# Bilinear sampling by matrix products: steps of 8 source rows by 14 columns for one block, with loads in long runs

## The chip, the cores and the metric

The kernel runs on one core of a Trainium2 chip. The metric is the device time of one execution in microseconds (us): 2909.47 us as the median of three runs before the change. TensorE is called PE, VectorE DVE, ScalarE ACT, GpSimd POOL and SyncE SP. SP and ACT both issue loads and stores to memory here, each through a queue of its own that is worked through in order; POOL issues some stores.

## The reference, cut to what matters

Two layers with residual sums over an input of 2 images, 512 channels, 64 by 64 pixels, float32. Layer 0 is a deformable convolution (16 groups of 32 channels, 9 points); layer 1 is a set of ordinary convolutions with permuted output rows. The change touches only the middle of layer 0:

```python
xproj = inp @ in_w + in_b                        # 512 channels per pixel
...                                              # depthwise 3x3, LayerNorm, GELU -> x1
offset = x1 @ off_w + off_b                      # per pixel, group and point: 2 numbers
mask = softmax((x1 @ mask_w + mask_b).reshape(N, H, W, G, P), -1)
out = _dcnv3_core(xproj, offset, mask)           # per group: 9 bilinear samples, weighted by mask
out = out @ out_w + out_b                        # projection
x = x + transpose(out)                           # residual
```

## The kernel before

For each image the kernel first computes `xproj` and stores it in memory (`proj_d`, one row of 512 floats for each pixel, with a border of 3). It also turns offsets and masks into a table in memory, `cell_d`: for each output pixel and group a window of 7 by 7 weights, which say how much of each of the 49 source pixels around it goes into the sum. `cell_d` is laid out by source row, so that a sampling step reads the weights ("masks" below) of some source pixels for all the output pixels that they reach. What lies farther off than the window goes by another path, which these inputs do not take.

The **sampling stage** then is a chain of matrix products. An image is worked off in 8 **units** (2 halves of 32 output rows times 4 quarters of 16 columns, so 512 output pixels). The four PSUM banks `ps[:, 0..3]` hold the sums of a unit, each for four groups of 32 channels. In a unit, `sample` (L1162) runs 8 steps. Step k takes KROWS = 5 source rows of KCOLS = 22 columns, 110 partitions, and for each of the 16 groups multiplies the sources `p_ring` (110 x 32) by the masks `w_ring` (110 x up to 176 output pixels of both blocks of 8 columns). Step 0 first clears each bank with one matmul of 512 columns (L1174), which waits for `s_ready`, the copy of that bank of the unit before to SBUF by ACT (the eviction, L893). After step 1 all four projections of the unit before (`project_sampled`, L1152; the 16 + 48 matmuls at L1148) run in one piece. DVE adds each to the residual (L1636), and when that is done it gives the bank free for the next projection.

The loads of a unit are issued in a fixed order on two engines:

- `load_weights` (L391 to L400): one DMA for each source row of a step and each block, 14 partitions with up to 7 separate runs of 128 floats (512 bytes). SP issues those of block 0, ACT those of block 1, 38 each per unit.
- `load_sources` (L402 to L409): SP alone, 10 DMAs per unit, each a source row of 22 partitions for 4 steps, in runs of 2 KB.

`w_ring` has 4 slots, `slot_free` (L417) makes the loads of step k wait until step k - 4 has been worked off. ACT's order within a unit is: its mask loads, a wait until the projections of the unit before are done, and then the four evictions as PE finishes the banks. Its loads for the next unit stand behind these evictions. SP does not evict, and so its loads can run ahead as slots come free.

Before the sampling stage begins, while the last masks are being computed, the sources and the masks of the first four steps are loaded already ("early" loads, L564, L567 and after in program order, on SP and ACT). Then, after a barrier (L380), SP loads half of the residual image (L567), both store the last masks (`store_cells`, L432), and only then the other loads of unit 0 follow. During the stage POOL and at its end SP and ACT store finished columns (`store_x1`, L443) to `mid_d`, in runs of 64 bytes at the end.

Of the kernel before, what the change touches and what calls it, by code (L numbers as in the profile page):

```python
# [33 lines left out]
ROWS = 8  # L34
# [30 lines left out]
KROWS, KCOLS = 5, QUARTER + WIN - 1  # L65
KSTEPS = 8
KWIN = KROWS + WIN - 1
REACHED = BLOCK + WIN - 1
W_TILE = 2 * KWIN * BLOCK * GROUPS
W_SLOTS = 4  # L70
# [104 lines left out]
def conv_preact_program(nc, x, chan, in_w, in_b, wom, bom, out_w, w31, wmain_o, w33_o, w1_o, wa_o,  # L175
                        bn, fuse, score, score_col, consts, out):
    with ExitStack() as ctx:
# [10 lines left out]
        proj_d = dram("proj_d", [PROWS, PCOLS, C])  # L188
# [90 lines left out]
        fill_out, w_zero = sem("fill_out"), sem("w_zero")  # L279
# [6 lines left out]
        w_in = [sem(f"w_in{k}") for k in range(W_SLOTS)]  # L286
# [33 lines left out]
        def after_far(per_step, count):  # L320
# [12 lines left out]
        (w_ring, p_ring, _, out_w_sb, s_buf) = views(  # L333
            [W_SLOTS, 2, KWIN, BLOCK * GROUPS], [KSTEPS, C], [13824], [CT, C], [CT, PX])
        assert W_SLOTS * W_TILE + KSTEPS * C == 15360
# [30 lines left out]

        W_DMAS = [2 * source_rows(k) for k in range(KSTEPS)]

# [22 lines left out]
        def load_weights(eng, h, q, k, block):  # L391

            slot = k % W_SLOTS
            for r in range(source_rows(k)):
                lo, hi = rows_of(k, r)
                src = bass.AP(tensor=cell_d.tensor,
                              offset=h * (HALF * W_R) + q * (2 * BLOCK * W_X) + ((KROWS * k + r) * W_R + block * (BLOCK * W_X) + lo * W_I + (WIN - 1) * W_J),
                              ap=[[W_X - W_J, REACHED], [W_I, hi - lo], [1, BLOCK * GROUPS]])
                at = r * KCOLS + block * BLOCK
                eng.dma_start(w_ring[at:at + REACHED, slot, block, r + lo:r + hi, :], src).then_inc(w_in[slot], 16)  # L400

        def load_sources(eng, h, q, part):  # L402

            for r in range(KROWS):
                steps = [k for k in range(4 * part, 4 * part + 4) if r < source_rows(k)]
                src = bass.AP(tensor=proj_d.tensor,
                              offset=h * (HALF * PCOLS * C) + q * (QUARTER * C) + (KROWS * 4 * part + r) * (PCOLS * C),
                              ap=[[C, KCOLS], [KROWS * PCOLS * C, len(steps)], [1, C]])
                eng.dma_start(p_ring[r * KCOLS:(r + 1) * KCOLS, steps[0]:steps[0] + len(steps), :], src).then_inc(p_in[part], 16)  # L409

        def w_needed(done, k):

            slot = k % W_SLOTS
            per = 16 * (W_DMAS[slot] + W_DMAS[slot + W_SLOTS])
            return done * per + 16 * (W_DMAS[slot] + (W_DMAS[k] if k >= W_SLOTS else 0))

        def slot_free(eng, done, k, wait):  # L417

            if k >= W_SLOTS:
                wait(eng, step_done, done * (KSTEPS - 1) + (k - W_SLOTS + 1))  # L420
            elif k == W_SLOTS - 1:
                wait(eng, bank_done, done * CT)
            else:
                wait(eng, step_done, done * (KSTEPS - 1) + (k + W_SLOTS + 1 - (KSTEPS - 1)))
# [32 lines left out]
        def _(sp):  # L457
# [24 lines left out]
            for r in (*range(BEFORE), *range(SIDE + BEFORE, PROWS)):  # L482
                sp.dma_start(proj_d[r], zeros[0:PCOLS, 0:C]).then_inc(zero_out, 16)
            for x0 in (0, SIDE + BEFORE):
                for col in range(BEFORE):
                    sp.dma_start(proj_d[BEFORE:SIDE + BEFORE, x0 + col], zeros[0:SIDE, 0:C]).then_inc(zero_out, 16)
# [20 lines left out]
            for n in range(IMAGES):  # L507
# [17 lines left out]
                def store_projection(c, cg):  # L525
                    for k in range(TILES):

                        sp.wait_ge(xp_sb, cg * TILES + (k + 1 + 2))
                        for r in range(2):
                            dst = bass.AP(tensor=proj_d.tensor, offset=c * (ROWS * PCOLS * C) + ((BEFORE + 2 * k + r) * PCOLS + BEFORE) * C,  # L530
                                          ap=[[C, SIDE], [1, C]])
                            sp.dma_start(dst, xp[r * SIDE:(r + 1) * SIDE, k % 2, :]).then_inc(xp_out[k % 2], 16)
# [21 lines left out]
                for part in range(2):  # L554
                    load_sources(sp, 0, 0, part)
                sp.dma_start(out_w_sb, out_w.rearrange("(t p) o -> p t o", p=P)).then_inc(outw_in, 16)
                sp.wait_ge(cell_out, led(CELLS_OUT * (n * (CHUNKS - 1) + CHUNKS // 2)))
                sp.wait_ge(w_zero, n + 1)
                for k in range(W_SLOTS):
                    load_weights(sp, 0, 0, k, 0)  # L560
# [9 lines left out]
                def unit_loads(h, q, first, done):  # L570
                    for k in range(first, KSTEPS):
                        if k == 0:
                            sp.wait_ge(step_done, done * (KSTEPS - 1) + (4 - (KSTEPS - 1)))
                            load_sources(sp, h, q, 0)
                        if k == 4 and first == 0:
                            sp.wait_ge(bank_done, done * CT)
                            load_sources(sp, h, q, 1)
                        slot_free(sp, done, k, waits)
                        load_weights(sp, h, q, k, 0)

                unit_loads(0, 0, W_SLOTS, n * UNITS_S)
                with sp.Fori(1, QUARTERS) as q:
                    unit_loads(0, q, 0, q + n * UNITS_S)
# [1410 lines left out]
```

## Time and profile before

| what | value |
|---|---|
| runs before | 2904.66, 2909.47 and 2920.64 us, median 2909.47 |
| profiled execution | 2910.91 us, its span 2909.1 us |
| mean granted clock of TensorE over the span | 0.869 of full speed |
| busy: PE, DVE, ACT, POOL | 74%, 56%, 20%, 12% of the span |
| sampling stage, image 0 | from 770 to 1159 us |
| sampling stage, image 1 | from 2156 to 2541 us |

How to read it: times in the rows are microseconds from the start of the span. The busy shares are means over stages with different limits; in the masks' stage before the sampling (about 190 to 770 us) DVE sets the pace, in the two layers' projections and convolutions it is PE. The change acts in the two sampling stages, some 774 us together, and so the views are taken there.

### The profile page before, as it was taken

Reading aid. Unit: us, or ns where it says so; the run is one execution under the profiler, and the core shown is the slowest. Engines: PE = TensorE matmul, PEld = TensorE weight load, DVE = VectorE, ACT = ScalarE, POOL = GpSimd, SP = SyncE. Lnnn points to the kernel's source line nnn. Section 1 sums busy time; section 2 is a strip of 40 time slices with the busy share of each in tenths; the row PEclk is TensorE's granted clock in tenths of the full one; section 3 lists DMA queues with packets and bytes.
Section 4 is the critical chain, followed back from the end, with each engine's and each line's share of the span. In section 5 each row is a group of like instructions: output and inputs, shape, how many; then the busy total and the mean of one; then the engine's idle time right before and its main releaser. Section 6 shows DMA issues by size and latency. Waiting matters only on the chain.

```text
span 2909.1 us, 31449 instructions
## 1 busy us (share of the span) xinstructions
PE 2155.7 (74%) x9514; PEld 1158.8 (40%) x9514; DVE 1624.3 (56%) x1950; ACT 571.6 (20%) x641; POOL 360.7 (12%) x311
## 2 busy tenths in 40 slices
PE   2778888887147687798875887888714878779887
PEld 1733333333023333386462333333302333338746
DVE  7527998898401111758283699988850111175815
ACT  0213333334000000200112333333310000020011
POOL 0020000000200000314013000000020000031412
PEclk9879899998568888899997999999956888989999
DMA  9241554445897776402161132233389766640211
GB/s 279 102 147 30 111 113 102 98 98 98 165 139 130 146 122 115 141 29 95 56 144 44 31 52 49 49 51 54 54 156 146 136 137 130 116 141 30 92 47 47
DMA packets 624222, 292.51 MB, mean 101 GB/s; under 512 B 466979, under 2 KB 572451, under 8 KB 620425
## 3 DMA queue, kind: packets, MB, share of 16 engines
q1 hardware_dynamic: 507065, 205.93, 33.0%
q0 software_dynamic: 16400, 57.16, 7.3%
q10 hardware_dynamic: 100672, 28.38, 6.7%
q8 instruction: 43, 0.70, 0.1%
q14 instruction: 42, 0.34, 0.0%
HBM read 190.83 MB, written 129.41 MB: 110 GB/s over the span
## 4 chain that ended last, share of the span: by engine, by line
PE 45%; DVE 25%; issue 12%; DMA 6%; SPq 4%; ACT 3%; ACTq 2%; POOL 1%; DVEq 0%; POOLq 0%
PE ps L1272 10%; PE ps L1248 8%; PE ps L1148 8%; PE ps L1133 7%; PE ps L1177 7%; DVE R L1594 5%; DMA R<-cell_d 4%; DVE R L1589 3%; ACTq L400 2%; SPq L567 2%; SPq L432 2%; DVE R L1582 2%; DVE R L1531 2%; DVE R L1552 1%; ACT R L851 1%
## 5 line engine op out<-in xcount | busy, mean ns | idle before, releaser
L1636 DVE SCALAR_TENSOR_TENSOR H<-ps,chan_sb,H 128x512 f32 x64 | 48.2, 753 | 673.4 <-PE ps L1148 673.4
L1272 PE MATMUL ps<-R 128*128 128x256 f32 x1728 | 378.9, 381 | 22.6 <-DVEq L1783 22.6
L1177 PE MATMUL ps<-R 110*32 110x176 f32 (+4 forms) x4096 | 278.8, 435 | 125.0 <-DMA R<-cell_d 124.9
L1272 PEld LDWEIGHTS ps<-R 128*128 128x128 f32 x1728 | 329.7, 191 | 72.8 <-DVEq L1783 23.8
L1133 PE MATMUL ps<-R 128*128 128x432 f32 x512 | 216.9, 587 | 99.5 <-ACT R L851 99.5
L1097 PE MATMUL ps<-H,R 128*128 (+1 forms) x576 | 254.5, 601 | 34.2 <-POOL R L667 34.2
L1248 PE MATMUL ps<-H,R 128*128 x512 | 230.8, 612 | 55.1 <-issue 29.3
L1589 DVE TENSOR_TENSOR R<-R 128x1600 f32<-128x1600 f32 x144 | 261.2, 1823 | 4.4
L1594 DVE TENSOR_TENSOR R<-R 128x1600 f32<-128x1600 f32 x144 | 262.0, 1820 | 0.5
L1177 PEld LDWEIGHTS ps<-R 110*32 110x32 f32 (+1 forms) x4096 | 150.3, 135 | 265.7 <-DMA R<-cell_d 131.3
L1121 PE MATMUL ps<-R 128*128 128x512 f32 x512 | 235.2, 602 | 0.0
L1148 PE MATMUL ps<-R 128*128 128x512 f32 x512 | 228.7, 605 | 3.3 <-ACT R L893 3.3
L1112 PE MATMUL ps<-R,K 128*128 128x512 f32 x256 | 142.8, 722 | 69.9 <-ACT R L834 69.9
L1174 PE MATMUL ps<-K,H 1*128 1x512 bf16 x64 | 38.6, 603 | 209.8 <-DMA R<-cell_d 107.0
L1133 PEld LDWEIGHTS ps<-R 128*128 128x128 f32 x512 | 108.2, 215 | 210.3 <-ACT R L851 112.8
L893 ACT ACTIVATE R<-ps 128x512 f32<-128x512 f32 x64 | 33.0, 603 | 782.4 <-PE ps L1177 782.4
L1097 PEld LDWEIGHTS ps<-H,R 128*128 128x128 f32 x576 | 110.4, 192 | 172.6 <-issue 172.6
L1248 PEld LDWEIGHTS ps<-H,R 128*128 128x128 f32 x512 | 99.3, 195 | 184.2 <-issue 184.2
L1531 DVE SCALAR_TENSOR_TENSOR R<-H,chan_sb,R 128x512 f32<-128x512 f32 x256 | 172.2, 751 | 0.0
L1148 PEld LDWEIGHTS ps<-R 128*128 128x128 f32 x512 | 98.2, 195 | 128.3 <-issue 124.6
L1121 PEld LDWEIGHTS ps<-R 128*128 128x128 f32 x512 | 93.4, 190 | 135.9 <-issue 135.9
L707 POOL DMA_INDIRECT out<-R,jobidx x64 | 77.4, 1209 | 439.5 <-DVEq L1851 362.1
(192 smaller groups left out, 2098.3 us busy)
## 6 DMA issues: line engine op xcount, KB each, us to landing
cell_d<-zero_d SPq DMA_DIRECT2D x18, 1568.0 KB, 11.7
cell_d<-R SPq DMA_DIRECT2D x420, 56.0 KB, 3.2
R<-proj_d SPq DMA_DIRECT2D x128, 176.0 KB
R<-cell_d SPq DMA_DIRECT2D x416, 49.0 KB
R<-cell_d ACTq DMA_DIRECT2D x416, 49.0 KB
proj_d<-R SPq DMA_DIRECT2D x134, 128.0 KB, 2.2
H<-in_x SPq DMA_DIRECT2D x8, 2048.0 KB, 22.2
om_d<-R SPq DMA_DIRECT2D x16, 864.0 KB, 3.5
```

What stands on the lines that cost most here:

```text
L707: pool.indirect_dma_start(out=out, out_offset=bass.IndirectOffsetOnAxis(ap=jobidx[:, slot, n:n + 1], axis=0), in_=rbuf[:, slot, :], in_off ...
L1097: ins = pe.matmul(ps[:, DW_BANKS[t], :], dwd[:, t, tap, :], H4[:, t, bass.ds(c * ROWS + tap // 3, ROWS), tap % 3:tap % 3 + SIDE], start=(t ...
L1112: ins = pe.matmul(ps[:, bank, 0:PX], mean_w, src[:, t, :], start=(t == 0), stop=(t == CT - 1))
L1121: pe.matmul(bank, hc[:, t, k * P:(k + 1) * P], in_w_sb[:, t, :], start=(t == 0), stop=False)
L1133: ins = pe.matmul(om_bank(k), y[:, t, k * P:(k + 1) * P], wom_sb[:, t, :], start=(t == 0), stop=(t == CT - 1))
L1148: ins = pe.matmul(ps[:, 4 + o, :], out_w_sb[:, t, o * P:(o + 1) * P], s_buf[:, t, :], start=(t == 0), stop=(t == CT - 1))
L1177: ins = pe.matmul(ps[j * GC:(j + 1) * GC, ct, :].rearrange("p (b f) -> p b f", b=2)[:, :, lo * BLOCK:hi * BLOCK], p_ring[0:rows, k, g * GC ...
L1248: ins = pe.matmul(ps[:, 2 * s + m, :], w, src[:, t, bass.ds(row + ky, ROWS), kx:kx + SIDE], start=(q == 0), stop=(q == len(ts) - 1))
L1272: ins = pe.matmul(ps[:, a % 4, half * QPX:(half + 1) * QPX], u[:, at:at + P], v[:, t, :, kx:kx + SIDE], start=(k == 0), stop=(k == 3 * til ...
L1531: ins = dve.scalar_tensor_tensor(out=dst, in0=src, scalar=w, in1=dst, op0=ALU.mult, op1=ALU.add)
L1589: chain.did(dve.tensor_tensor(prod[:, q % 2], tx, u, ALU.mult))
L1594: return dve.tensor_tensor(acc, acc, prod[:, q % 2], ALU.add)
```

## The change

A step now takes 8 source rows by 14 columns (112 partitions) for one block of 8 output columns. A unit is 2 blocks of 5 steps, so 10 steps (`STEPS_S`); there are five slots, one for each k (`w_slot`: three in `w_early`, two in `w_late`). A slot keeps its masks with the strides of `cell_d`, so that a source row of a step is one run per partition, up to 1472 floats (5888 bytes), with the columns of the other block's outputs in it, which no product uses. `proj_d` is laid out as [row mod 8][column][row div 8][channel], so that one source row of all 5 steps is one run of 2560 floats (10 KB) on 14 partitions. Both kinds of load are shared by row: SP issues rows 0 to 3, ACT rows 4 to 7, 48 and 44 DMAs per unit. The projections of the unit before are spread: one after each of the steps 1, 3, 5 and 7. Early loads are 3 steps of block 0 only. The late slots lie where other buffers were, and are cleared after the barrier by DVE and POOL (`late_zero`).

The diff, cut to its core:

```diff
-KROWS, KCOLS = 5, QUARTER + WIN - 1
-KSTEPS = 8
+KROWS, KCOLS = 8, BLOCK + WIN - 1
+KSTEPS = 5
...
-W_SLOTS = 4
+BLOCKS = QUARTER // BLOCK
+W_TILE = KWIN * W_I
+EARLY = 3
+STEPS_S = BLOCKS * KSTEPS
...
-        proj_d = dram("proj_d", [PROWS, PCOLS, C])
+        proj_d = dram("proj_d", [KROWS, PCOLS, PSTEPS, C])
...
+        MINE = {"sp": range(0, 4), "act": range(4, KROWS)}
+
+        def load_weights(eng, rows, h, q, block, k):
+
+            for r in rows:
+                if r < source_rows(k):
+                    lo, hi = rows_of(k, r)
+                    size = (hi - lo - 1) * W_I + BLOCK * GROUPS
...
+                                  ap=[[W_X - W_J, KCOLS], [1, size]])
+                    at = (r + lo) * W_I
+                    eng.dma_start(w_slot[k][r * KCOLS:(r + 1) * KCOLS, at:at + size], src).then_inc(w_in[k], 16)
...
+        def load_sources(eng, rows, h, q, block):
+
+            for r in rows:
+                steps = sum(r < source_rows(k) for k in range(KSTEPS))
...
+                              ap=[[P_X, KCOLS], [1, steps * C]])
...
+        def unit_loads(eng, rows, wait, h, q, done, first):
+
+            for block in range(BLOCKS):
+                if not first:
+                    if block:
+                        wait(eng, bank_done, done * CT)
+                    else:
+                        wait(eng, step_done, done * (STEPS_S - 1) + (KSTEPS - (STEPS_S - 1)))
+                    load_sources(eng, rows, h, q, block)
+                for k in range(KSTEPS):
+                    if block:
+                        wait(eng, step_done, done * (STEPS_S - 1) + (k + 1))
+                    elif k < first:
+                        continue
+                    elif first:
+                        wait(eng, late_zero[k - EARLY], done // UNITS_S + 1)
+                    elif k == KSTEPS - 1:
+                        wait(eng, bank_done, done * CT)
+                    else:
+                        wait(eng, step_done, done * (STEPS_S - 1) + (KSTEPS + k + 1 - (STEPS_S - 1)))
+                    load_weights(eng, rows, h, q, block, k)
...
                 def unit(h, q, first, done):
-                    for k in range(first, KSTEPS):
-                        slot_free(act, done, k, held)
-                        load_weights(act, h, q, k, 1)
+                    unit_loads(act, MINE["act"], held, h, q, done, first)
                     held(act, o_ps, done * CT + CT)
...
-                    for k in range(KSTEPS):
-                        pe.wait_ge(w_in[k % W_SLOTS], w_needed(done, k))
-                        if k % 4 == 0:
-                            pe.wait_ge(p_in[k // 4], done * (16 * KROWS) + 16 * KROWS)
+                    for s in range(STEPS_S):
+                        b, k = s // KSTEPS, s % KSTEPS
+                        pe.wait_ge(w_in[k], (done * BLOCKS + (b + 1)) * (16 * source_rows(k)))
+                        if k == 0:
+                            pe.wait_ge(p_in[b], done * (16 * KROWS) + 16 * KROWS)
...
-                        if not first and k == 1:
-                            for o in range(CT):
-                                project_sampled(o, done)
+                        if not first and s in (1, 3, 5, 7):
+                            project_sampled(s // 2, done)
```

How it moves instructions. On **PE**, the loop over the units, from the first step to behind the projections; L1177 is the sampling matmul and L1148 the projection of before, L1174 the clearing of a bank. Before:

```order
L1174 MATMUL ps<-K,H 128x512
L1177 MATMUL ps<-R 32x2x40 x4
L1177 MATMUL ps<-R 32x2x80 x16
L1156 REGISTER_ALU
L1148 MATMUL ps<-R 128x512 x4
...
L1148 MATMUL ps<-R 128x512 x8
L1177 MATMUL ps<-R 32x2x88 x16
```

And of the change, where L1177 is the clearing, L1180 the sampling matmul and L1150 the projection:

```order
L1177 MATMUL ps<-K,H 128x512
L1180 MATMUL ps<-R 32x64 x4
L1180 MATMUL ps<-R 32x112 x16
L1158 REGISTER_ALU
L1150 MATMUL ps<-R 128x512 x4
L1180 MATMUL ps<-R 32x112 x32
L1158 REGISTER_ALU
L1150 MATMUL ps<-R 128x512 x4
L1168 REGISTER_ALU
L1180 MATMUL ps<-R 32x48 x16
```

The matmuls of a step are narrower (64, 112 or 48 columns instead of 80, 160, 176, 128 or 48), and the four projections no longer stand together behind step 1.

On **ACT**, the place behind the evictions, where the loads of the next unit begin. Before (the eviction is L893, a mask load L400):

```order
L893 ACTIVATE R<-ps 128x2x32x8 x4
L897 UNCONDITIONAL_BRANCH
L897 ISA
L400 ISA
L400 DMA R<-cell_d 14x128
L400 ISA
L400 DMA R<-cell_d 14x2x128
```

And of the change (the eviction is L895, a source load L414, a mask load L405):

```order
L903 UNCONDITIONAL_BRANCH
L903 ISA
L414 ISA
L414 DMA R<-proj_d 14x2560
...
L414 DMA R<-proj_d 14x2048
L414 ISA
L414 DMA R<-proj_d 14x2048
L377 REGISTER_ALU
L405 ISA
L405 DMA R<-cell_d 14x1024
L405 ISA
L405 DMA R<-cell_d 14x1248
```

Four source loads now stand ahead of ACT's first mask load of a unit, and a mask load is one run per partition.

## Rows read from the trace of the kernel before

**Rows 1.** Waits by engine and line (us in total, times, longest).
```profile
PE ps L1177 <- DMA R<-cell_d: 124.9, 10, 48.3
PE ps L1174 <- DMA R<-cell_d: 107.0, 14, 10.4
```
**Rows 2.** Windows: from:to, us, busy us of each engine, PE clock, DMA share, GB/s.
```profile
770.00:1159.00 389.00, 268.70 (x2338) 127.45 (x2338) 45.80 (x64) 16.52 (x32) 20.35 (x12) 0.81 0.80 137
2156.00:2541.00 385.00, 267.92 (x2338) 127.73 (x2338) 45.78 (x64) 16.52 (x32) 20.40 (x12) 0.82 0.77 139
```
**Rows 3.** Timeline of PE: one unit's end, the next one's beginning.
```profile
865.73 12.84 PE L1177 MATMUL ps<-R 110*32 110x176 f32 x192
887.23 0.60 PE L1174 MATMUL ps<-K,H 1*128 1x512 bf16 x1 [8.66 <-DMA R<-cell_d]
887.76 0.50 PE L1177 MATMUL ps<-R 110*32 110x80 f32 x8
...
893.43 14.00 PE L1148 MATMUL ps<-R 128*128 128x512 f32 x32
```
**Rows 4.** Timeline of ACT over the same stretch.
```profile
878.08 1.58 ACT L893 ACTIVATE R<-ps 128x512 f32<-128x512 f32 x3 [38.94 <-PE ps L1177]
879.28 0.33 ACTq L400 DMA_DIRECT2D R<-cell_d  x1
879.53 0.62 ACT L893 ACTIVATE R<-ps 128x512 f32<-128x512 f32 x1
879.77 16.60 ACTq L400 DMA_DIRECT2D R<-cell_d  x29
```
**Rows 5.** Chain that ended last: pieces of such units (start, us).
```profile
881.29 5.73 DMA R<-cell_d
...
907.43 13.13 PE ps L1177 x176
...
964.72 3.36 DMA R<-cell_d
```
**Rows 6.** Timeline of PE: end of unit 0's sampling and of unit 7's, both images.
```profile
829.63 7.92 PE L1177 MATMUL ps<-R 110*32 110x176 f32 x128 [48.22 <-DMA R<-cell_d]
...
1139.31 2.87 PE L1177 MATMUL ps<-R 110*32 110x128 f32 x64 [4.66 <-DMA R<-cell_d]
...
2215.60 7.96 PE L1177 MATMUL ps<-R 110*32 110x176 f32 x128 [48.27 <-DMA R<-cell_d]
...
2521.33 2.81 PE L1177 MATMUL ps<-R 110*32 110x128 f32 x64 [4.49 <-DMA R<-cell_d]
```
**Rows 7.** Windows: what loads moved (columns as in rows 2).
```profile
731.00:735.00 4.00, 0.00 (x0) 0.00 (x0) 0.82 (x1) 3.07 (x1) 2.79 (x2) 0.50 0.70 183
742.00:744.00 2.00, 0.00 (x0) 0.00 (x0) 1.97 (x2) 0.00 (x0) 2.00 (x1) 0.50 0.66 249
749.00:754.00 5.00, 0.00 (x0) 0.00 (x0) 4.93 (x4) 0.00 (x0) 0.00 (x0) 0.50 1.09 133
874.00:904.00 30.00, 21.34 (x185) 10.43 (x178) 2.89 (x4) 2.07 (x4) 0.00 (x0) 0.83 0.93 148
```
**Rows 8.** Timeline of SP: what it issued in these windows and for unit 0.
```profile
729.40 4.45 SPq L409 DMA_DIRECT2D R<-proj_d  x10
733.90 0.39 SPq L556 DMA_DIRECT2D R<-in_out_w  x1
744.43 8.75 SPq L400 DMA_DIRECT2D R<-cell_d  x20
...
825.15 8.06 SPq L400 DMA_DIRECT2D R<-cell_d  x18
```
**Rows 9.** Timeline of POOL: its last stores of finished columns of image 0.
```profile
1125.62 3.36 POOL L443 DMA_DIRECT2D mid_d<-H  x2 [112.46 <-DVE H L1636]
1140.22 3.37 POOL L443 DMA_DIRECT2D mid_d<-H  x2 [11.24 <-issue]
```
**Rows 10.** Chain that ended last: the end of image 0's stage.
```profile
1159.22 16.32 DMA mid_d<-H
```

More of the change, by code:

```diff
@@ L285, in conv_preact_program @@
         p_in = [sem(f"p_in{k}") for k in range(2)]
-        w_in = [sem(f"w_in{k}") for k in range(W_SLOTS)]
+        w_in = [sem(f"w_in{k}") for k in range(KSTEPS)]
         step_done, bank_done = sem("step_done"), sem("bank_done")
@@ L389, in map_rows @@
             return [H4[:, t, 1 + h * HALF:1 + (h + 1) * HALF, 1:SIDE + 1] for t in range(CT)]
[L391 to L400, printed above, removed]
@@ L411, in w_needed @@
[L411 to L424, printed above, removed]
+        MINE = {"sp": range(0, 4), "act": range(4, KROWS)}
@@ new lines, in load_sources @@
+        def load_sources(eng, rows, h, q, block):
+            for r in rows:
+                steps = sum(r < source_rows(k) for k in range(KSTEPS))
+                src = bass.AP(tensor=proj_d.tensor,
+                              offset=h * (HALF // KROWS * C) + q * (QUARTER * P_X) + (r * P_RHO + block * (BLOCK * P_X)),
+                              ap=[[P_X, KCOLS], [1, steps * C]])
+                eng.dma_start(p_ring[r * KCOLS:(r + 1) * KCOLS, block, 0:steps, :].rearrange("p k c -> p (k c)"), src).then_inc(p_in[block], 16)
@@ L553, in _ @@
                 sp.wait_ge(om_ready, led((n + 1) * CHUNKS))
-                for part in range(2):
-                    load_sources(sp, 0, 0, part)
+                for b in range(BLOCKS):
+                    load_sources(sp, range(KROWS), 0, 0, b)
                 sp.dma_start(out_w_sb, out_w.rearrange("(t p) o -> p t o", p=P)).then_inc(outw_in, 16)
-                sp.wait_ge(cell_out, led(CELLS_OUT * (n * (CHUNKS - 1) + CHUNKS // 2)))
+                sp.wait_ge(cell_out, led(CELLS_OUT * (n * (CHUNKS - 1) + CHUNKS // 2 + 1)))
                 sp.wait_ge(w_zero, n + 1)
-                for k in range(W_SLOTS):
-                    load_weights(sp, 0, 0, k, 0)
+                for k in range(EARLY):
+                    load_weights(sp, MINE["sp"], 0, 0, 0, k)
                 store_offsets(CHUNKS - 1, (n + 1) * CHUNKS - 1)
@@ L568, in _ @@
                 store_cells(sp, CHUNKS - 1, range(TILES // 2), cell_last)
-                def unit_loads(h, q, first, done):
-                    for k in range(first, KSTEPS):
[L572 to L581, printed above, removed]
+                unit_loads(sp, MINE["sp"], waits, 0, 0, n * UNITS_S, EARLY)
                 with sp.Fori(1, QUARTERS) as q:
-                    unit_loads(0, q, 0, q + n * UNITS_S)
+                    unit_loads(sp, MINE["sp"], waits, 0, q, q + n * UNITS_S, 0)
                 sp.wait_ge(cell_out, led(CELLS_OUT * (n + 1) * (CHUNKS - 1)))
@@ L876, in _ @@
                 cells(CHUNKS - 1, n * CHUNKS + CHUNKS - 1, True)
-                act.wait_ge(cell_out, led(CELLS_OUT * (n * (CHUNKS - 1) + CHUNKS // 2)))
+                act.wait_ge(cell_out, led(CELLS_OUT * (n * (CHUNKS - 1) + CHUNKS // 2 + 1)))
                 act.wait_ge(w_zero, n + 1)
-                for k in range(W_SLOTS):
-                    load_weights(act, 0, 0, k, 1)
+                for k in range(EARLY):
+                    load_weights(act, MINE["act"], 0, 0, 0, k)
                 barrier(act, ph(n, PH_CELLS))
@@ L894, in unit @@
                                        ps[:, ct, :].rearrange("p (b r q) -> p b r q", b=2, q=BLOCK), ACT.Copy).then_inc(s_ready, 1)
-                unit(0, 0, W_SLOTS, n * UNITS_S)
+                unit(0, 0, EARLY, n * UNITS_S)
                 with act.Fori(1, QUARTERS) as q:
```

63 lines of the change are left out of this document (31 added, 32 removed).

## The prediction

> **What bounds the kernel now.** I read the list of waits first, then the windows of the two stages that the change touches, then the timelines of PE and ACT around one change of units, and last the chain that ended last.
>
> The list of waits shows PE waiting for sources and masks (`R<-cell_d`): 14 times at the clearing matmul, 107.0 us in all, and 10 times at a sampling matmul, 124.9 us, of which two waits of 48 us are the stages' beginnings [rows 1, 6]. In the two stages, 389 and 385 us long, PE is busy for 269 and 268 us, and the loads move 137 to 139 GB/s on the average [rows 2]. So a stage is a chain of PE work with one wait at each of 14 changes of units (7 per image).
>
> The timelines show what that wait is. PE ends a unit at 865.73 + 12.84 = 878.57 and starts the next at 887.23, 8.66 us later; the mean of the 14 is 107.0 / 14 = 7.6 [rows 1, 3]. ACT copies the banks out as PE ends them and only then issues its mask loads of the next unit: the first at 879.28, 0.7 us after PE's end, and 29 more in 16.60, so 0.57 us each [rows 4]. Five of these loads must land before PE can begin, and the chain shows exactly such a landing, 5.73 us, as the piece that ended last; its shortest of that kind is 3.36 us [rows 5]. SP's own loads run ahead of this. **The wait is ACT's: eviction, issue, landing.** The loads issued there, and the bytes before them, set the price of the change.
>
> **The change part by part.**
>
> *PE.* Step 0 and 1 of a unit took 893.43 - 887.23 = 6.2 us, the projections 13.93 and steps 2 to 7 13.13 us, 33.3 in all [rows 3, 5]. Steps 2 to 7 are 4 x 176 + 128 + 48 = 880 columns for each of 16 groups, so 14.9 ns a column. Now two blocks of 64 + 3 x 112 + 48 = 448 columns are done, 896 instead of 1120. Step 0 needs 4 times a clearing of 0.53 us and (0.44 us for 80 columns [rows 3]) 0.36 us for 64, that is 3.6. The other 832 columns cost 12.4, the projections 13.9 as before, and three more changes between sampling and projection some 0.4, an estimate from the 0.1 us by which pieces overlap or miss in [rows 3]. Sum 30.3 us: **3.0 us less per unit**, all of it on the path.
>
> *The wait.* ACT has eight loads to issue ahead of PE's step 0 instead of five: four of sources (143, 143, 115 and 115 KB, 516 together) and four of masks (57, 70, 82 and 82 KB, 292 together). SP's share of these is freed earlier, by steps 4 and 5 of the unit before, and so is out of the way. But at PE's end SP is let go for the masks of steps 3 and 4 (330 and 204 KB) and the sources of block 1 (573 KB). So 0.81 MB of ACT's and 1.1 MB of SP's, 1.91 MB, start together behind the last matmul. The lower bound counts issue alone: 0.7, eight loads at the fastest rate seen, 8.75 / 20 = 0.44 us [rows 8], and the shortest landing, 3.36: 7.6 us, as long as now. Bytes set the rest. No row shows loads of 14 partitions with runs of 6 to 10 KB. The nearest are: the sources of before, 22 partitions in 2 KB runs, at 183 GB/s; out_w, 128 partitions in 2 KB runs, at 249; masks on both queues, 14 partitions in 512 byte runs, at 133 [rows 7, 8]. The 1.91 MB take 10.4, 7.7 and 14.4 us at these rates. To this I add 1.9 us in which little flows: the 0.7 before ACT's first load and 1.2, chosen as a third of the shortest landing. That gives 12.2, 9.6 and 16.3 us. **I take 12.2**: run length goes up, which speaks for 183 or more, but the reach of a load falls from 22 partitions to 14, which speaks against 249. The period of a unit is then 30.3 + 12.2 = 42.5 us; it was (304.6 + 300.6) / 14 = 43.2, from the end of unit 0 to the end of unit 7 in both images (837.55 to 1142.18 and 2223.56 to 2524.14 [rows 6]).
>
> *Bytes over a whole unit.* Masks grow from 3.21 to 5.21 MB, since a run now carries the other block's columns too; sources from 1.71 to 2.18 MB, since the columns at the seam are loaded twice: 4.92 to 7.39 MB. At 183 GB/s that is 40.4 us, just under 42.5, so it hides; at 148, the rate around such a change of units before [rows 7], it is 50 us, and then it is the bound. This cover is thin.
>
> The Trainium skill, page "SBUF — State Buffer", section "Door 1: The DMA port swizzle (why `[64,N]` ≈ `[32,N]`)", says that the bandwidth of a DMA depends on how many of the 16 ports its partitions reach, and gives 104 GB/s as measured for 16 partitions. By that a unit's 7.39 MB in loads of 14 partitions would take 71 us, and the time would be some 3328 us (an estimate from that page); two queues that reach different ports could do better. The trace does not confirm the figure as a limit for both queues together: two of them with 14 partitions each moved 133 GB/s at 512 byte runs [rows 7].
>
> *Inside a unit.* The slots are five instead of four, so a load may start a whole block before it is needed. SP issues 48 loads, ACT 44, at 0.44 to 0.57 us some 21 to 27 us out of 42: no bound.
>
> *Unit 0.* At 825.15 SP, done with the stores of the last masks, issues 18 loads in 8.06 us, and PE ends at 837.55 [rows 6, 8]. Now 28 loads wait there, 8 for the rest of block 0 and 20 for block 1, 12.5 us: PE ends about 4 us later, **+4 per image**. The clearing of the late slots by DVE and POOL comes right after the barrier, more than 50 us ahead; it hides there.
>
> *Stores.* POOL's two last pairs of stores were begun at 1125.62 and 1140.22 and are 64 byte runs; SP's and ACT's last stores ended the stage, 16.32 us from 1159.22 [rows 9, 10]. The first of POOL's pairs waits for the projection of an earlier unit, which now ends in step 7 instead of behind step 1, some 15 to 20 us later. POOL's stores then overlap SP's and ACT's last ones by about 8 us, and all go to the same memory: **+7 per image**, bounded by 0 (they fit side by side) and 14. The same stores met loads in the middle of the stage before and I leave 3 us per image for that, where the old sums held more.
>
> **The sum**, against the profiled execution of 2910.91: 14 periods P instead of 605.2 us, 2 x 3 for the stores in the middle, 2 x 4 and 2 x 7: 2910.9 + 14 P - 577.2. With P = 42.5: 2928.7. That execution was 1.4 us above the median of the runs, so against the median **2927 us**, 0.6% slower. No change is at P = 41.2. A measurement of this kernel can tell about 0.5%, 14.5 us, from no change, so it is faster below 2895 (P under 40.2) and slower above 2924 (P over 42.3).
>
> **The rivals.**
>
> *My forecast*: P from 40.7 to 44.5, so 2902 to 2955, where the rate behind the last matmul lies between 220 and 150 GB/s. Chance 0.40.
>
> *Loads become the bound all through a unit.* Long runs give no more rate than short ones, because a load of 14 partitions can't take in more; PE then waits inside the units too. P is 7.39 MB by the rate: 50 us at 148 GB/s (3032 us), 55.6 at 133 (3111). For it: the masks' 133 GB/s with the DMA engines' share at 1.09, full, and the 183 of 22 partitions. Against it: at 512 bytes a run, the fullness may be that of many small pieces. The range is P 44.5 to 56, 2955 to 3116. Chance 0.25.
>
> *Long runs pay, and the kernel is faster.* The mechanism is the same wait behind the last matmul: if the 1.91 MB go at 249 GB/s or more, it is 7.6 to 10 us. It decides at P = 40.2, so a wait of 9.9 us and a rate of 240 GB/s. For it: out_w's 249 GB/s with the engines' share at only 0.66, and two queues that fill different partitions. Against it: out_w reached 128 partitions. At 249, P is 39.9 (2891); at the bound by issue P is 37.9 (2863). Range 2863 to 2902. Chance 0.35, of which about five sixths below 2895.
>
> *The runs are not long in fact*, since they are cut in pieces on the way: then the rates are those of the second case, and its chance includes this. The number of packets of the page's queue table would show it.
>
> **How the numbers follow.** Of my own case two fifths lie under 2924, 0.16 the same and 0.24 slower. The slow case gives 0.25 slower. The fast case gives 0.29 faster and 0.06 the same. So faster 0.29, same 0.22, slower 0.49. The range reaches down to 2864, where hardly anything is left out, and up to 3050 (P = 51.3), which leaves out the upper two fifths of the slow case, 0.10. Within it the likeliest case has its own range, 2902 to 2955.
>
> **What would show it.** In PE's timeline the piece from the first clearing to the end of a unit should be about 30.3 us, with four single projections of 3.5 us; if PE has waits within it, the loads are the bound. The wait at the clearing should be near 12 us: under 10 and the long runs pay, over 14 and they do not. ACT's timeline should show eight loads right after the evictions, in about 4 us. A window over the first 10 us of such a wait should show 180 to 190 GB/s. Unit 0 should end about 4 us later against the barrier, and the last stores should take over 20 us instead of 16.32. I am wrong if the wait is shorter than now although ACT issues more, or if PE's own part does not shrink by 3 us.

## The result and the profile after

The changed kernel takes 3017.22 us (median of 4 runs, 3007.39 to 3024.57) beside 2907.78 of the kernel before on the same chip: **slower, ratio 1.0369, 95% interval 1.0347 to 1.0390**. The direction was forecast, the size was not: 0.6% forecast, 3.7% measured. The profiled execution's span is 3005.5 us, 96.4 more than before; the sum had forecast 17.8.

The waits of PE in the changed kernel (L1177 is the clearing, L1180 the sampling matmul; us in total, times, longest), where [rows 1] had 107.0 and 124.9:

```profile
PE ps L1177 <- DMA R<-cell_d: 214.0, 14, 21.1
PE ps L1180 <- DMA R<-cell_d: 129.3, 17, 54.7
```

The wait at a change of units has doubled, to 214.0 / 14 = 15.3 us; the two waits at the stages' beginnings are 54.7 instead of 48. The windows of the two stages, with columns as in [rows 2]:

```profile
768.00:1201.00 433.00, 258.46 (x2848) 137.35 (x2848) 48.58 (x67) 16.52 (x32) 23.03 (x13) 0.76 0.91 166
2202.00:2634.00 432.00, 257.16 (x2850) 138.34 (x2850) 48.84 (x65) 16.52 (x32) 23.08 (x13) 0.77 0.91 166
```

PE is busy for 258 us a stage where it was 268, so the matmuls did get cheaper, but by 10 us and not by the 24 of eight units at 3.0. The DMA engines' share rose from 0.77 to 0.80 up to 0.91, and yet only 166 GB/s are moved, for loads of half as many bytes again. PE's clock fell from 0.81 to 0.76 of full speed, as PE stands still longer. The timeline of PE for one unit with a wait ahead of it and the next unit's beginning:

```profile
911.11 0.60 PE L1177 MATMUL ps<-K,H 1*128 1x512 bf16 x1 [12.16 <-DMA R<-cell_d]
...
921.03 3.58 PE L1180 MATMUL ps<-R 112*32 112x112 f32 x64
928.16 1.89 PE L1180 MATMUL ps<-R 84*32 84x48 f32 x64
933.61 3.58 PE L1180 MATMUL ps<-R 112*32 112x112 f32 x64
940.75 2.62 PE L1180 MATMUL ps<-R 112*32 112x112 f32 x64
956.61 0.60 PE L1177 MATMUL ps<-K,H 1*128 1x512 bf16 x1 [13.24 <-DMA R<-cell_d]
```

Once begun, this unit runs through without a wait, from 911.11 to 943.37, 32.3 us. The loads are late only at its beginning. But not all waits are alike: eight of the 14 lie between 10.9 and 14.0 us (mean 12.8), six between 17.0 and 21.1 (mean 18.6). What the queues (q1 is SP's, q10 ACT's: packets, MB, share of 16 engines' time) moved in a short wait, 943.37 to 956.61:

```profile
q1 hardware_dynamic: 320, 1.10, 47.3%
q10 hardware_dynamic: 249, 0.89, 40.0%
```

and in a long one, 988.78 to 1007.94:

```profile
q1 hardware_dynamic: 641, 1.84, 59.4%
q10 hardware_dynamic: 280, 1.01, 31.9%
```

The short wait is what was forecast in bytes: 1.99 MB, 1.1 of it SP's. The long one has 0.74 MB more on SP's queue: masks of the next unit's first block, which SP had issued before PE's end and which had not been moved yet. In the unit ahead of this wait (956.61 to 988.78) SP's queue had moved 1.91 MB, in the one ahead of the short wait (911.11 to 943.37) 2.64; why it fell behind is not shown. ACT issued its first source load at 989.42, but until 995.42 only SP's queue moved anything to speak of:

```profile
q1 hardware_dynamic: 369, 0.96, 92.7%
```

The packet records of the trace (a packet here is one run of a load) say the same of all 14 waits. In the eight short ones ACT's first source packet began 1.6 to 2.2 us after PE's end, behind 0.13 to 0.34 MB of SP's; in the six long ones 4.6 to 7.6 us after it, behind 0.45 to 1.00 MB. Two of the six, the waits ahead of unit 5 of each image, also meet POOL's stores of finished columns (q0 is POOL's); from 1039.58 to 1057.91 POOL's queue moved

```profile
q0 software_dynamic: 750, 2.93, 57.4%
```

The windows of the rate: in a short wait and just after it, with both queues busy (915 to 930), with SP's alone (933 to 936), in a long wait, and over units 1 to 4 of the first image up to POOL's stores:

```profile
899.00:911.00 12.00, 0.00 (x0) 0.00 (x0) 0.00 (x0) 1.53 (x4) 0.00 (x0) 0.60 0.89 190
911.00:915.00 4.00, 3.89 (x44) 1.59 (x48) 0.00 (x0) 0.00 (x0) 0.00 (x0) 0.50 0.94 190
915.00:930.00 15.00, 15.00 (x177) 8.35 (x167) 2.89 (x4) 0.00 (x0) 0.00 (x0) 0.89 0.87 182
933.00:936.00 3.00, 3.00 (x50) 1.87 (x52) 1.45 (x2) 0.00 (x0) 0.00 (x0) 1.00 0.99 143
989.00:1008.00 19.00, 0.06 (x1) 0.07 (x1) 0.00 (x0) 1.35 (x3) 0.00 (x0) 0.62 0.91 149
864.00:1037.00 173.00, 125.47 (x1364) 65.86 (x1365) 21.72 (x30) 6.19 (x12) 0.00 (x0) 0.81 0.89 157
```

In these windows two queues move 182 to 190 GB/s while both are busy, and SP's alone 143, with the engines' share at 0.99 in loads of 14 partitions and 10 KB runs. Over four units it is 157. The first 10 us of the waits from 943.37 and 988.78 moved 154 and 148 GB/s, where the prediction wanted 180 to 190; only that from 899 had 189.

### The profile page after: what moved, and what is told of

Read it like the earlier page. It is cut to its first block, busy times and chain, and to the rows that moved or that the text cites. A ratio compares the mean times of both kernels' runs of the same rounds, so it can differ in the third digit from the quotient of the medians.

```text
span 3005.5 us, 33895 instructions
## 1 busy us (share of the span) xinstructions
PE 2133.8 (71%) x10538; PEld 1180.5 (39%) x10538; DVE 1629.2 (54%) x1952; ACT 571.7 (19%) x641; POOL 360.8 (12%) x313
## 3 DMA queue, kind: packets, MB, share of 16 engines
q10 hardware_dynamic: 61248, 59.01, 11.2%
## 4 chain that ended last, share of the span: by engine, by line
PE 43%; DVE 24%; issue 12%; DMA 9%; SPq 4%; ACT 3%; ACTq 3%; POOL 1%; DVEq 0%; POOLq 0%
PE ps L1274 10%; PE ps L1250 8%; PE ps L1150 8%; PE ps L1135 7%; DMA R<-cell_d 7%; PE ps L1180 6%; DVE R L1596 5%; DVE R L1591 3%; SPq L444 2%; SPq L580 2%; DVE R L1584 2%; DVE R L1533 2%; DMA mid_d<-H 1%; DVE R L1554 1%; ACT R L855 1%
## 5 line engine op out<-in xcount | busy, mean ns | idle before, releaser
L1180 PE MATMUL ps<-R 112*32 112x112 f32 (+2 forms) x5120 | 244.9, 351 | 129.5 <-DMA R<-cell_d 129.3
L1177 PE MATMUL ps<-K,H 1*128 1x512 bf16 x64 | 38.6, 602 | 316.7 <-DMA R<-cell_d 214.0
L1180 PEld LDWEIGHTS ps<-R 112*32 112x32 f32 (+1 forms) x5120 | 171.2, 133 | 234.6 <-DMA R<-cell_d 136.8
L1150 PE MATMUL ps<-R 128*128 128x512 f32 x512 | 247.4, 630 | 3.3 <-ACT R L895 3.3
L1123 PE MATMUL ps<-R 128*128 128x512 f32 x512 | 235.2, 602 | 0.0
L895 ACT ACTIVATE R<-ps 128x512 f32<-128x512 f32 x64 | 33.0, 603 | 871.1 <-PE ps L1180 871.1
L1150 PEld LDWEIGHTS ps<-R 128*128 128x128 f32 x512 | 97.8, 201 | 124.7 <-issue 120.9
L1177 PEld LDWEIGHTS ps<-K,H 1*128 1x128 bf16 x64 | 6.3, 99 | 329.8 <-issue 225.6
```

Source lines behind the costliest of these rows:

```text
L1123: pe.matmul(bank, hc[:, t, k * P:(k + 1) * P], in_w_sb[:, t, :], start=(t == 0), stop=False)
L1150: ins = pe.matmul(ps[:, 4 + o, :], out_w_sb[:, t, o * P:(o + 1) * P], s_buf[:, t, :], start=(t == 0), stop=(t == CT - 1))
L1180: ins = pe.matmul(ps[j * GC:(j + 1) * GC, ct, b * (HALF * BLOCK) + lo * BLOCK:b * (HALF * BLOCK) + hi * BLOCK], p_ring[0:rows, b, k, g * G ...
```

## The experiments

Three questions: is it the order of ACT's loads, the number of bytes, or the rate; and what sets the rate. Ratios are to the kernel before in the same job; the changed kernel's is 1.0369. Differences in us are between medians of different jobs, in which the kernel before took 2907.78 to 2915.35 us, so some 8 us of each are uncertain.

**1. Partitions spread.** `column * 8 + row` instead of `row * 14 + column`:

```diff
-eng.dma_start(w_slot[k][r * KCOLS:(r + 1) * KCOLS, at:at + size], src)
+eng.dma_start(w_slot[k][r:KROWS * KCOLS:KROWS, at:at + size], src)
```

> The 14 columns of a source row lie on every eighth partition (column * 8 + row) instead of on 14 neighbours; bytes, runs, order and queues are those of the changed kernel, but for rows 6 and 7 of step 4, which are loaded too (0.06 MB a block) and meet masks of zero. Theory 1 (a load of 14 neighbouring partitions is limited by the partitions that it fills): packets of 10 KB, 0.7 to 1.2 us in the changed kernel, take 0.6 us or less, the waits at the clearing fall from a mean of 15.3 us to 9 or less, the time to about 2930 us. Theory 2 (the rate is set at the memory's side or by the engines, whatever the partitions): packets and waits stay, and the time stays at 3017 us within 15.

Measured: 3031.93 us, ratio 1.0407 (1.0370 to 1.0445): no gain. The window of one unit:

```profile
908.00:957.00 49.00, 34.75 (x356) 17.23 (x356) 5.79 (x8) 2.06 (x4) 0.00 (x0) 0.78 0.55 156
```

and what SP issued in it, from SP's timeline:

```profile
900.82 19.70 SPq L405 DMA_DIRECT2D R<-cell_d  x20
```

The engines are busy only 0.55 of the time for 156 GB/s, 284 GB/s per full share (156 / 0.55), where the changed kernel has 157 / 0.89 = 176 over units 1 to 4. So spreading a load over partitions does relieve the engines, by a third and more. The packets of 10 KB took 0.46 us on SP's queue and 0.50 on ACT's (medians of these units; 0.99 and 0.94 in the changed kernel), as theory 1 had it. The waits at the clearing fell to 161.6 / 14 = 11.5 us and not to 9, and PE now waits in the middle of units too. For an issue now takes 19.70 / 20 = 0.99 us of SP, where it was 0.4 to 0.5 at best, and SP's 48 loads fill the whole period of 48 to 49 us. One limit was exchanged for another; the run answers the question on the rate and not the one on the time.

**2. ACT's loads ahead of its evictions.** The sources and the masks of steps 0 to 2 of the next unit's first block:

```diff
+                def ahead(h, q, done):
+                    held(act, step_done, done * (STEPS_S - 1) + (KSTEPS - (STEPS_S - 1)))
+                    load_sources(act, MINE["act"], h, q, 0)
+                    for k in range(AHEAD):
+                        held(act, step_done, done * (STEPS_S - 1) + (KSTEPS + k + 1 - (STEPS_S - 1)))
+                        load_weights(act, MINE["act"], h, q, 0, k)
...
+                    if after is not None:
+                        ahead(*after, done + 1)
                     held(act, o_ps, done * CT + CT)
```

> ACT issues its sources and the masks of steps 0 to 2 of the next unit's first block ahead of the evictions, when SP does, instead of behind them. Rival (order alone: the wait is eviction, issue and landing on ACT, and the rate hardly matters): the wait at the clearing falls from 15.3 to some 4 us, the time to about 2850. Theory 1 (bytes at a limited rate): a unit's 7.39 MB at 165 to 190 GB/s need 39 to 45 us in any order, PE waits elsewhere, and the time is between 2890 and 2970 us.

Measured: 2880.09 us, ratio 0.9885 (0.9851 to 0.9919), 137 us less than the changed kernel and 1.2% less than the kernel before. In the first image the units take 34.0 to 44.2 us. PE's timeline (L1197 is the clearing, L1200 the sampling):

```profile
907.44 0.60 PE L1197 MATMUL ps<-K,H 1*128 1x512 bf16 x1 [3.98 <-DMA R<-cell_d]
...
925.92 1.18 PE L1200 MATMUL ps<-R 112*32 112x64 f32 x32 [1.45 <-DMA R<-cell_d]
...
947.04 0.60 PE L1197 MATMUL ps<-K,H 1*128 1x512 bf16 x1 [5.94 <-DMA R<-cell_d]
...
967.12 1.19 PE L1200 MATMUL ps<-R 112*32 112x64 f32 x32 [2.57 <-DMA R<-cell_d]
```

and its window over two units:

```profile
907.00:985.00 78.00, 64.80 (x712) 34.08 (x712) 11.58 (x16) 4.13 (x8) 0.00 (x0) 0.88 0.91 190
```

The waits at the clearing fall to a third, 69.7 us in all, but now PE waits in the middle too, at step 5, and the load share stays at 0.91. So order was a large part of the time; that what is left is bytes at a limited rate is the likely reading, with the load share at 0.91. The result lies between the two expectations.

**3. Short runs.** Masks as before, only the own block's columns:

```diff
-                                  ap=[[W_X - W_J, KCOLS], [1, size]])
+                                  ap=[[W_X - W_J, KCOLS], [W_I, hi - lo], [1, BLOCK * GROUPS]])
```

> Masks in runs of 512 bytes, only the columns of the own block (3.21 instead of 5.21 MB per unit), all else as in the changed kernel. If bytes count and a short run costs no more per byte: waits fall by about a quarter, to 11 us, time about 2955. If short runs go at the 133 GB/s that the masks of the kernel before showed: 24 us for masks instead of 28 at 187, waits shorter by 1 us at most, 3000 to 3020. If long runs pay as the change supposes: slower than 3030.

Measured: 2957.48 us, ratio 1.0158 (1.0118 to 1.0197), 60 us less than with long runs. Twelve of its 14 waits at the clearing are 11.2 to 12.4 us, and in all of these ACT's first source packet comes 1.6 to 2.2 us after PE's end: with 2.0 MB less in a unit SP's queue is no longer behind. The two others, 23.3 and 23.8 us, are again those ahead of unit 5, where POOL's stores moved 3.15 MB in each wait; so these stores do cost time at a change of units. Bytes count, and runs of 5888 bytes did not carry them cheaply enough to make up for 62% more of them.

**4. The other block's sources later.**

```diff
                     if block:
-                        wait(eng, bank_done, done * CT)
+                        wait(eng, step_done, done * (STEPS_S - 1) + 1)
```

> The sources of block 1 (1.09 MB, SP's half ahead of ACT's first loads in time) are issued by both engines only after step 0 of the unit, so they no longer compete in the wait. Theory 1 (bytes behind PE's last matmul): 0.57 MB of SP's less at 187 GB/s, 3.1 us less a wait, some 40 us in all: about 2975, if step 5 does not wait for them later. Rival (order alone): no change, 3017 within 15.

Measured: 3016.73 us, ratio 1.0381 (1.0313 to 1.0450): no change; my expectation failed. In the wait from 942.17 to 959.39 SP's queue moved

```profile
q1 hardware_dynamic: 543, 1.28, 50.2%
q10 hardware_dynamic: 320, 1.13, 41.8%
```

What left the wait came back as masks: in eleven of the 14 waits, where the changed kernel has six, ACT's first source packet came 3.9 to 6.9 us after PE's end, behind 0.55 to 0.97 MB of SP's. SP's loads were no fewer, only later, so it was not enough to put them elsewhere.

**5. More bytes in the middle.** Masks of block 1, steps 1 and 2, loaded a second time into unused memory:

```diff
+                    if block and k in TWICE:
+                        load_weights(eng, rows, h, q, block, k, spare[:, (k - 1) * 1472:k * 1472])
```

> The changed kernel, with the masks of block 1's steps 1 and 2 loaded a second time into unused memory (1.32 MB more per unit, in the middle of a unit, by both engines; steps 1 and 2 wait for these too). Theory 2 (the loads are the bound all through a unit, at the stage's 165 GB/s, and the wait at the clearing is only where it shows): 8 us more per unit, 3120 to 3145 us. Rival (only what stands behind PE's last matmul counts, the middle of a unit has room): at most 3040.

Measured: 3067.43 us, ratio 1.0472 (1.0404 to 1.0541), 50 us more than the changed kernel by the medians and 30 by the ratios, between the two expectations. The periods show why: after the first unit they are 44.7, 46.6, 66.6, 60.3, 49.2 and 45.0 us in the first image, where the changed kernel has 46.6, 45.5, 51.3, 50.0, 44.4 and 46.3. Three of these six units take the additional 1.32 MB for nothing, one pays 4.8 us, and two pay 10 and 15, more than the 8 of the whole price. The loads are the bound in some units and not in all; that there is room where the queues would have run empty before PE's end is likely, but not shown.

**6. One source load of 56 partitions** instead of four of 14:

```diff
+            src = bass.AP(tensor=proj_d.tensor,
...
+                          ap=[[P_RHO, count], [P_X, KCOLS], [1, KSTEPS * C]])
```

> The changed kernel, with each engine's four source rows of a block in one load of 56 neighbouring partitions instead of four loads of 14 (the same runs of 10 KB; rows 6 and 7 of step 4 too). If a load is limited by the partitions that it fills: the packets of 10 KB take 0.4 to 0.5 us instead of 0.7 to 1.2, 4 us less per unit, 2930 to 2960 us. If the partitions don't matter: only three issues of 0.45 us less behind PE's last matmul, 3000 or more.

Measured: 3194.28 us, ratio 1.0943 (1.0899 to 1.0986), far slower, which no theory had. ACT issued its source load at 916.25, and PE began at 935.71, 19.5 us later:

```profile
935.71 0.60 PE L1177 MATMUL ps<-K,H 1*128 1x512 bf16 x1 [20.21 <-DMA R<-cell_d]
```

By the trace's packet records the 56 packets of 10 KB of this load ran from 917.75 to 931.17, four at once (five for 0.07 us in all); of ACT's loads of 14 partitions in the changed kernel (from 945.26) up to 14 ran at once. In the page "DMA: Bandwidth & Descriptors" of the Trainium skill, section "Why a DMA increments its semaphore by 16 and not by 1", stands that a load of SP or ACT runs on the largest number of engines, 16 at most, that divides the slowest dimensions of both its sides. This source's slowest dimension is 4, and its other side has 56 partitions: four engines would take 14 runs of 10 KB each, and the trace agrees. The stage's load share of 0.67 at 140 GB/s, against 0.91 at 166, fits with few engines working long. So this run says nothing on partitions.

**7. Both edits that helped.** ACT's loads ahead, and short runs.

> Both edits that helped: ACT's loads ahead of the evictions, and masks in runs of 512 bytes. 5.39 MB per unit are 28 us at 190 GB/s, less than PE's 32: if bytes and order are all, the period is 34 to 35 us and the time 2820 to 2850. If short runs stay at 133 GB/s the period is 40 us and the time 2895 to 2920.

Measured: **2813.11 us, ratio 0.9648 (0.9609 to 0.9687)**. PE's timeline (L1196 is the clearing, L1199 the sampling):

```profile
946.26 0.38 PE L1196 MATMUL ps<-K,H 1*128 1x512 bf16 x1 [0.41 <-DMA R<-cell_d]
...
962.86 1.16 PE L1199 MATMUL ps<-R 112*32 112x64 f32 x32 [0.55 <-DMA R<-cell_d]
...
977.92 0.38 PE L1196 MATMUL ps<-K,H 1*128 1x512 bf16 x1 [0.56 <-DMA R<-cell_d]
```

The period is 31.7 us, in which PE waits for 1 us, and the clearing itself takes 0.38 us instead of 0.60, as the clock no longer falls (1.00 from 946 to 978). The two edits add up: 60 and 137 us alone, 204 together.

**8. The kernel before, with ACT's loads ahead.**

> The kernel before, with ACT's mask loads of the next unit's steps 0 to 2 issued ahead of the evictions. If its wait of 7.6 us was order (its 4.92 MB need 33 us at the 148 GB/s seen, no more than PE's 33.3): about 5 us less per unit, 2830 to 2850. If its loads were the bound as well: within 15 us of 2909.

Measured: 2899.77 us, ratio 0.9958 (0.9937 to 0.9979): 0.4% only, so the second expectation came true. There the waits at the clearing fell from 107.0 to 86.2 us, and are not gone. With four slots SP's and ACT's loads all start with the last steps of a unit: the load share from 945 to 951 us was 0.59, and from 955 to 961, in the wait, 1.05:

```profile
945.00:951.00 6.00, 6.00 (x84) 2.83 (x80) 0.00 (x0) 0.00 (x0) 0.00 (x0) 1.00 0.59 87
951.00:955.00 4.00, 4.00 (x84) 2.53 (x80) 0.00 (x0) 0.00 (x0) 0.00 (x0) 1.00 0.79 193
955.00:961.30 6.30, 0.32 (x16) 0.09 (x4) 0.00 (x0) 2.06 (x4) 0.00 (x0) 0.80 1.05 165
```

So the change, without its long runs of masks and with ACT's loads in place, is worth 3% more than the old kernel with the same order (0.9648 against 0.9958).

**9. Only ACT's sources ahead.**

```diff
-AHEAD = 3
+AHEAD = 0
```

> As the run with ACT's loads ahead of the evictions, but only its four source loads of the next unit's first block go ahead; all its masks stay behind. Of ACT's 0.81 MB that PE's step 0 needs, 0.52 go ahead. If the bytes behind the evictions set the wait: about two thirds of the 137 us, so 2925 us within 15. If it is ACT's empty queue in the last third of a unit that costs (1.47 MB could go there, 0.52 do): about one third, 2970.

Measured: 2976.70 us, ratio 1.0163 (1.0083 to 1.0242), 41 of the 137 us by the medians, 60 of 141 by the ratios. That is nearer to the third that the theory of the idle queue gave than to two thirds. But its four runs reach from 2943.46 to 2990.66, so the share is only known roughly. It speaks for what work ACT's queue has in the last part of a unit, more than for what of it PE's next step needs, and does not show it.

**10. Rows shared otherwise between the queues.**

```diff
-        MINE = {"sp": range(0, 4), "act": range(4, KROWS)}
+        MINE = {"sp": (0, 1, 4, 5), "act": (2, 3, 6, 7)}
```

> The changed kernel, with SP issuing rows 0, 1, 4, 5 and ACT rows 2, 3, 6, 7 (before: 0 to 3 and 4 to 7), so that the two queues fill partitions 28 apart instead of 56. By the page SBUF - State Buffer of the Trainium skill, partitions 32 apart share a port. If ports limit the loads: packets of 5888 bytes, 0.47 to 0.55 us when both queues are busy, take 0.6 or more, and the time is over 3040. If they don't: 3017 within 15.

Measured: 3044.99 us, ratio 1.0437 (1.0387 to 1.0487), 28 us more by the medians and 20 by the ratios, whose intervals just touch. A window with both queues busy, and units 1 to 4 of the first image up to POOL's stores:

```profile
905.00:930.00 25.00, 21.40 (x217) 11.19 (x218) 2.89 (x4) 0.00 (x0) 0.00 (x0) 0.77 0.91 128
858.00:1055.00 197.00, 130.04 (x1359) 67.20 (x1360) 21.72 (x30) 6.19 (x12) 0.00 (x0) 0.77 0.90 139
```

The first has 128 / 0.91 = 141 GB/s per full share, where the changed kernel moved 182 / 0.87 = 209 from 915 to 930; but these two stretches are not alike. Over the same four units it is 139 / 0.90 = 154 against 176. The same loads in the same runs go at seven eighths of the rate, because of the partitions that the two queues fill at the same time; packets of 5888 bytes took 0.59 us on SP's queue and 0.60 on ACT's, against 0.50 and 0.48 (medians of these units). The Trainium skill, page "SBUF — State Buffer", section "Door 1: The DMA port swizzle (why `[64,N]` ≈ `[32,N]`)", has partitions 32 apart on the same port; by that rule this sharing should slow the loads, and the trace agrees, with 154 against 176.

**11. The projections together again**, all four after step 1:

```diff
-                        if not first and s in (1, 3, 5, 7):
-                            project_sampled(s // 2, done)
+                        if not first and s == 1:
+                            for o in range(CT):
+                                project_sampled(o, done)
```

> The changed kernel, with all four projections of the unit before after step 1, as in the kernel before. Then steps 4 to 9 follow one another without pause, and SP's loads of the next unit, let go by steps 4 to 8, have some 10 us less lead: if bytes at a limited rate set the wait, it grows by 5 us or more, 3070 us or more. If the lead doesn't matter: 3000 to 3017, since PE changes over less often.

Measured: 3108.76 us, ratio 1.0665 (1.0616 to 1.0714), 92 us more. PE's timeline of a unit's end:

```profile
924.87 15.04 PE L1150 MATMUL ps<-R 128*128 128x512 f32 x32
939.84 6.97 PE L1180 MATMUL ps<-R 112*32 112x112 f32 x160
947.97 1.84 PE L1180 MATMUL ps<-R 112*32 112x112 f32 x32 [1.16 <-DMA R<-cell_d]
951.60 1.90 PE L1180 MATMUL ps<-R 112*32 112x112 f32 x32 [1.79 <-DMA R<-cell_d]
954.33 0.95 PE L1180 MATMUL ps<-R 84*32 84x48 f32 x32 [0.82 <-DMA R<-cell_d]
970.55 0.60 PE L1177 MATMUL ps<-K,H 1*128 1x512 bf16 x1 [15.27 <-DMA R<-cell_d]
```

Now PE waits in the last steps as well, and the time is over the 3070 of the first expectation. Spreading the projections is a good part of the change: it gives the loads time.

**12. The last masks stored by POOL**, on top of 7:

```diff
-                store_cells(sp, CHUNKS - 1, range(TILES // 2), cell_last)
...
-                store_cells(act, CHUNKS - 1, range(TILES // 2, TILES), cell_last)
...
+                store_cells(pool, CHUNKS - 1, range(TILES), cell_last)
```

> The fastest version so far (ACT's loads ahead, masks in runs of 512 bytes), with the stores of the last masks at a stage's beginning issued by POOL instead of SP and ACT, which then issue unit 0's loads at once. If unit 0 only waits for SP's place in the order, PE's wait of 52 us at the beginning of each stage falls to about 30 (SP still loads the residual first, 27 us): 2765 to 2785 us. If the stores themselves are in the way, or reach memory too late for unit 4: 2813 or more.

Measured: **2787.19 us, ratio 0.9567 (0.9545 to 0.9589)**, the fastest. PE's wait at the beginning fell from 52 to 43 us and not to 30 (L1196 is the sampling):

```profile
819.23 6.96 PE L1196 MATMUL ps<-R 112*32 112x112 f32 x160 [42.99 <-DMA R<-cell_d]
```

SP still loads the residual first and then needs 27.30 us for the 28 loads of unit 0, which go beside POOL's stores.

## Why the prediction missed

*What bounds the kernel.* The reading of [rows 3 to 5], eviction, ACT's issue, landing, held for the changed kernel: experiment 2 shows it by taking the loads from behind the evictions, 137 us. For the kernel before it held only in part: there the same step left 86.2 of the 107.0 us (experiment 8), so bytes counted as well.

*The wait.* This is the step that failed, in one clause: "SP's share of these is freed earlier, by steps 4 and 5 of the unit before, and so is out of the way." Freed it is, moved it is not. In eight waits it was out of the way, and these took 12.8 us in the mean where 12.2 were forecast (the prediction's own 10.4 and 1.9 make 12.3). In the six others ACT's first source packet came 4.6 to 7.6 us after PE's end, behind up to 1.0 MB of SP's, and they took 18.6. The mean of 15.3 is 3.1 above the forecast, over 14 units 43 us. POOL's stores have a part in two of the six; the prediction kept 3 us per image for them, and how much of these two waits is theirs is not shown.

*Bytes over a whole unit.* "So it hides ... This cover is thin": it did not hide. 183 GB/s came from a short window of a load of 22 partitions; over units 1 to 4 the changed kernel reached 157, since ACT's queue stood empty in the last part of a unit (in the 6 us before each end of a unit of the first image it moved at most 0.03 MB, SP's 0.67 to 0.84) and SP's alone carried 143. At 157 a unit's 7.39 MB need 47 us, over the 42.5 that I took. So the period of 48.1 us lies where the second case, loads as the bound, had put it, at 44.5 to 56: from unit 0's end to unit 7's it is 846.60 to 1182.70 and 2279.10 to 2616.80, and (336.1 + 337.7) / 14 = 48.1. But that case said that PE waits inside the units too, all through, and it does not: the waits gather at the clearing (likely because five slots let the loads run ahead through a unit), and by experiment 5 some units have room for 1.32 MB more. That loads of 14 neighbouring partitions take in no more is borne out by experiment 1, and by 10 to a smaller part. The 104 GB/s for 16 partitions of the Trainium skill's page "SBUF — State Buffer", section "Door 1: The DMA port swizzle (why `[64,N]` ≈ `[32,N]`)", is not what these loads showed: one queue alone, in loads of 14 partitions, moved 143.

*The other rivals.* Long runs did not pay: experiment 3, without those of the masks, is faster by 60 us. Nor were the runs cut in pieces on the way. From 768 to 1184 there were

```profile
DMA packets 48316, 69.68 MB, mean 167 GB/s; under 512 B 35472, under 2 KB 36340, under 8 KB 46735
```

and the 48316 - 46735 = 1581 of 8 KB or more are the 7 x 224 = 1568 source runs of seven units and few others.

*PE.* 30.3 us forecast, 32.3 measured in a unit without waits: PE's part shrank by 1.0 us and not by 3.0, one of the signs that the prediction had named for being wrong. Two steps of 112 columns take 3.58 us, 16.0 ns a column and not 14.9. The first projection of a unit takes 3.7 to 5.3 us, 4.4 in the mean, instead of 3.5: in the wait the granted clock falls to 0.50, the 1.2 GHz level, and is still there in the unit's first steps (from 911 to 915 in the windows above). Where it was back at 1.00 in time (962.86 to 966.50) the projection took 3.70; in the kernel before it was back when the projections began (1.00 from 893.4 to 897). Over 14 units the 2.0 us are 28.

*The sum.* By its own formula a period of 48.1 gives 2910.9 + 673.4 - 577.2 = 3007, and the profiled execution took 3007.39. Against 42.5 that is 14 times 5.6 us: 3.1 of the wait, 2.0 of PE and 0.5 of waits within units. Less the 6 us that the sum kept apart for stores, 72 of the 78.6 us that it missed by lie there. That the formula comes out is in part luck, as its terms for unit 0 and the stores were both off.

*Unit 0 and the stores.* Counted from each stage's first clearing, unit 0 ended 10.7 and 9.4 us later, not 4 (846.60 from 768.42, before 837.55 from 770.06; 2279.10 from 2202.09, before 2223.56 from 2155.95): its sampling waited for block 1's loads one by one. The last stores took 18.95 and 21.06 us instead of 16.32 and 16.33, not 7 more but 2.6 and 4.7, and POOL's last two pairs began at 1181.40 and 1194.28, late as foreseen. The first adds 12 us to the sum over both images, the second takes 7 away, so the two mis-sizings cancel in part.

## What to carry to other kernels

Ask of a transfer that is let go early not when it may start but when its bytes are through: here a queue that had work left at the critical moment made what was issued after it late, on the other queue as well. A rate from a short window of other shapes is no cover for a sum that lies within 5% of it. Long runs that carried 62% more bytes, which nobody uses, were not worth their price here, and loads that can be issued ahead of an eviction should not stand behind it.

## What the runs showed of the hardware

- An issue of a load to every eighth partition took 0.99 us of SP, one to 14 neighbouring partitions 0.4 to 0.5 when the queue was not full.
- Which partitions two queues fill at the same time changed the rate over four units from 176 to 154 GB/s per full share of the engines, with nothing else changed; spread over every eighth partition it was 284 in one unit.
- Joining four loads of 14 partitions into one of 56 made the kernel slower by 5 to 6% (ratio 1.0943 against 1.0369); the joined load's 56 packets ran four at once, those of the loads of 14 partitions up to 14.
- ACT's first source load of a unit, issued while SP's queue was still full, did not overtake what SP had issued before: in the long wait from 988.78 SP's queue moved 0.96 MB before ACT's first packet, 6.0 us after its issue at 989.42; in the short one from 943.37 it came 1.2 us after its issue at 944.07.
